# Feed-forward stage of a vision tower: flat groups of 512 tokens in place of images of 196

## What was changed

The 25,088 tokens of all images are taken as 49 groups of 512, four tokens to each of 128 partitions. `h0`, `r` and the output are laid out flat for this; the scratch tensor of the class tokens goes. `up` moves 512 columns per matmul. Its 192 rows are split into 128 and a remainder of 64; the high and low parts of the remainder are stacked in one tile of 128 rows, so that five matmuls stand for six. `down` moves the high and the low part of the weights side by side (384 columns) against the high part of the Gelu, and 192 against the low part; VectorE then adds the two halves of the result. ScalarE makes the Gelu twice, once rounded to fp32r, in place of a Gelu and a copy. The weights are split in a block ahead of the stage. GpSimd keeps the class tokens' `r` in the residual phase, and the experts phase normalises them itself; it also loads the second expert weights itself. Semaphores for the phases' maxima are shared.

```diff
+GROUP, SUB = 512, 4
...
+    N = p.B * S
+    groups = N // GROUP
...
+    w1a_hi, w1a_lo = (p.persistent(n, [128, FC * 128], F32R) for n in ("w1a_hi", "w1a_lo"))
+    w1b_hi, w1b_lo = (p.persistent(n, [128, FC * 128], F32R) for n in ("w1b_hi", "w1b_lo"))
+    w2hl = p.persistent("w2hl", [128, FC, 2, D], F32R)
...
+                act.wait_ge(weights_loaded, 64)
+                nc.scalar.copy(w1a_hi[:], w1[:, 0, :])
+                nc.scalar.copy(w1b_hi[:], w1[:, 1, :]).then_inc(high_ready, 1)
...
+        t1_hi, t1_lo = sb("f_t1_hi", [128, 2, GROUP], F32R), sb("f_t1_lo", [128, 2, GROUP], F32R)
+        t2_top, t2 = sb("f_t2_top", [128, GROUP], F32R), sb("f_t2", [128, 2, GROUP], F32R)
+        lower = sb("f_lower", [128, 1])
...
+        gT = sb("gT", [128, 3, GROUP])
...
+        ps_u, ps_o = ps("ps_u", [128, 3, GROUP]), ps("ps_o", [128, 2, 512])
...
+                    pool.wait_ge(ln_ready, done(g))
+                    nc.gpsimd.tensor_tensor(h[:, q].rearrange("p t e -> p (t e)"), h[:, q].rearrange("p t e -> p (t e)"),
+                                            b2[:], ALU.add).then_inc(hb_ready, 1)
...
+                def up(g, q):
+                    pe.wait_ge(t_split, done(g))
+                    for f in range(FC):
+                        if f >= 3:
+                            pe.wait_ge(gelu_ready, FC * g + f - 2)
+                        elif not is_first(g):
+                            pe.wait_ge(gelu_ready, FC * g + f - 2)
+                        cols = slice(f * 128, (f + 1) * 128)
+                        parts = ((w1a_hi, t1_hi), (w1a_lo, t1_hi), (w1a_hi, t1_lo), (w1b_hi, t2), (w1b_lo, t2))
+                        for i, (ws, xs) in enumerate(parts):
+                            mm = nc.tensor.matmul(ps_u[:, f % 3, :], ws[:, cols], xs[:, par, :],
+                                                  start=(i == 0), stop=(i == 4))
                         mm.then_inc(hidden_ready, 1)
...
+                def down(g, q):
                     par = q % 2
+                    pe.wait_ge(gT_split, FC * g + FC)
+                    for t in range(SUB):
+                        if t >= 2 or not is_first(g):
+                            pe.wait_ge(o_ready, 4 * g + t - 1)
                         for f in range(FC):
+                            toks = slice(t * 128, (t + 1) * 128)
+                            nc.tensor.matmul(ps_o[:, t % 2, 0:2 * D], gT_hi[:, par, f, toks],
+                                             w2hl[:, f].rearrange("p a e -> p (a e)"),
+                                             start=(f == 0), stop=False)
+                            mm = nc.tensor.matmul(ps_o[:, t % 2, D:2 * D], gT_lo[:, par, f, toks], w2hl[:, f, 0, :],
+                                                  start=False, stop=(f == FC - 1))
+                        mm.then_inc(down_ready, 1)
...
+                def body(g, q, left):
                     if left >= 2:
+                        turn_r(g + 2, (q + 2) % 4)
                     if left >= 1:
+                        up(g + 1, (q + 1) % 4)
                     if left >= 2:
+                        turn_ln(g + 2, (q + 2) % 4)
+                    down(g, q)
+
+                images(pe, groups, body, 5, 4, 4)
...
+                def copy_ln(g, q):
                     par = q % 2
+                    act.wait_ge(ln_turned, done(g))
+                    if not isinstance(g, int) or g >= 2:
+                        act.wait_ge(hidden_ready, FC * (g - 1))
+                    act.wait_ge(t_split, before(g))
+                    nc.scalar.copy(t1_hi[:, par, :], ps_l[:, 0, :])
+                    nc.scalar.activation(t2_top[:], ps_l[:, 1, :], ACT.Copy, scale=lower[:]).then_inc(t_hi_ready, 1)
+
+                def gelus(g, q):
                     par = q % 2
+                    for f in range(FC):
+                        act.wait_ge(hidden_ready, FC * g + f + 1)
+                        if f >= 3:
+                            act.wait_ge(gT_split, FC * g + f - 2)
+                        elif not is_first(g):
+                            act.wait_ge(gT_split, FC * g + f - 2)
+                        if f == 0 and (not isinstance(g, int) or g >= 2):
+                            act.wait_ge(down_ready, 4 * (g - 1))
+                        nc.scalar.activation(gT_hi[:, par, f, :], ps_u[:, f % 3, :], ACT.Gelu, bias=b1[:, f:f + 1])
+                        nc.scalar.activation(gT[:, f % 3, :], ps_u[:, f % 3, :], ACT.Gelu, bias=b1[:, f:f + 1]
+                                             ).then_inc(gelu_ready, 1)
...
+                def round_r(g, q):
                     par = q % 2
+                    dve.wait_ge(r_loaded[par], landed(g, par))
+                    dve.wait_ge(rn_ready, before(g))
                     for m in range(2):
+                        ins = nc.vector.tensor_scalar(rn16[:, m, :], r[:, par, m, :],
                                                       p.rmean[:, m:m + 1], p.rf[:, m:m + 1],
                                                       ALU.subtract, ALU.mult)
                     ins.then_inc(rn_rounded, 1)
+                    dve.wait_ge(rn_rounded, done(g))
+                    dve.wait_ge(rn_turned, freed(g))
+                    nc.vector.tensor_copy(rn[:, par], rn16[:]).then_inc(rn_ready, 1)
+
+                def norm(g, q):
                     par = q % 2
+                    marks.start(g)
+                    dve.wait_ge(rn_turned, done(g))
+                    dve.wait_ge(h0_loaded[q], landed4(g, q))
+                    hq = h[:, q].rearrange("p t e -> p (t e)")
+                    nc.vector.scalar_tensor_tensor(out=hq, in0=ps_r[:, 0:SUB * D],
+                                                   scalar=p.col("n_unit", 1), in1=hq,
                                                    op0=ALU.mult, op1=ALU.add).then_inc(h_ready, 1)
+                    dve.wait_ge(h_ready, done(g))
+                    for t in range(SUB):
+                        ins = nc.vector.bn_stats(stats[:, t, :], h[:, q, t, :])
+                    marks.add(ins)
+                    marks.wait()
+                    nc.vector.memset(idle[:], 0.0)
+                    for t in range(SUB):
+                        ins = nc.vector.bn_aggr(mv[:, par, t, :], stats[:, t, :])
+                    ins.then_inc(var_ready, 1)
+                    dve.wait_ge(rstd_ready, done(g))
+                    dve.wait_ge(ln_turned, freed(g))
+                    for t in range(SUB):
+                        nc.vector.tensor_scalar(ln[:, par, t, 0:D], h[:, q, t, :], mv[:, par, t, 0:1],
+                                                rstd[:, par, t:t + 1], ALU.subtract, ALU.mult)
+                        ins = nc.vector.tensor_scalar(ln[:, par, t, D:256], h[:, q, t, 128:D], mv[:, par, t, 0:1],
+                                                      rstd[:, par, t:t + 1], ALU.subtract, ALU.mult)
                     ins.then_inc(ln_ready, 1)
+
+                def split_ln(g, q):
+                    par = q % 2
+                    dve.wait_ge(t_hi_ready, done(g))
+                    nc.vector.tensor_tensor(t1_lo[:, par, :], ps_l[:, 0, :], t1_hi[:, par, :].bitcast(F32), ALU.subtract)
+                    nc.vector.tensor_tensor(t2[:, par, :], ps_l[:, 1, :], t2_top[:].bitcast(F32),
+                                            ALU.subtract).then_inc(t_split, 1)
+
+                def split_g(g, q):
+                    par = q % 2
+                    for f in range(FC):
+                        dve.wait_ge(gelu_ready, FC * g + f + 1)
+                        nc.vector.tensor_tensor(gT_lo[:, par, f, :], gT[:, f % 3, :], gT_hi[:, par, f, :].bitcast(F32),
+                                                ALU.subtract).then_inc(gT_split, 1)
+
+                def combine(g, q):
+                    par = q % 2
+                    dve.wait_ge(hb_ready, done(g))
+                    dve.wait_ge(out_stored[par], landed(g, par))
+                    for t in range(SUB):
+                        dve.wait_ge(down_ready, 4 * g + t + 1)
+                        nc.vector.tensor_tensor(o[:, par, t, :], ps_o[:, t % 2, D:2 * D], h[:, q, t, :],
+                                                ALU.add).then_inc(o_half, 1)
+                        dve.wait_ge(o_half, 4 * g + t + 1)
+                        nc.vector.tensor_tensor(o[:, par, t, :], ps_o[:, t % 2, 0:D], o[:, par, t, :],
+                                                ALU.add).then_inc(o_ready, 1)
...
+                def body(g, q, left):
                     if left >= 2:
+                        norm(g + 2, (q + 2) % 4)
                     if left >= 3:
+                        round_r(g + 3, (q + 3) % 4)
                     if left >= 1:
+                        split_g(g + 1, (q + 1) % 4)
+                    if left >= 2:
+                        split_ln(g + 2, (q + 2) % 4)
+                    combine(g, q)
+
+                images(dve, groups, body, 5, 4, 4)
...
```

(208 more changed lines are left out.)

218 lines of the change are left out of this document (63 added, 155 removed).

## The program it belongs to

```python
    h = _L0_tok_ref(x, L0_tok_W, L0_tok_b)
    h = h + _L0_attn_ref(_layernorm(h, axis=-1), L0_attn_w_in, L0_attn_w_out)   # ends: return fake_quant(rn)
    h = h + _L0_ffn_ref(_layernorm(h, axis=-1), ...)
    # in _L0_ffn_ref: tokens 0 to 5 of an image go through gated expert pairs, all others through
    patch_out = _gelu(patch_tokens @ moe0_W1 + moe0_b1) @ moe0_W2 + moe0_b2     # 192 -> 768 -> 192
```

## Baseline

| what | value |
|---|---|
| median time of three executions | 5659.01 us |
| profiled execution: span | 5660.2 us |
| PE busy / DVE busy / ACT busy / POOL busy, whole span | 3230.7 / 4790.9 / 3982.3 / 1576.2 us |
| PE busy in 4800 to 5000 us (feed-forward loop) | 190.79 of 200 us |
| DVE / ACT / POOL busy there | 131.62 / 102.62 / 78.78 us |
| matmuls whose line is in the feed-forward loop | L1429 `up`, L1441 `down`, L1402 and L1413 turns |

### Profiler output for the unedited kernel

One profiled execution on the slowest core, in us unless ns is written; L12 is line 12 of the kernel. 1 busy time (PEld: TensorE's weight loads), 2 busy tenths in 40 slices (PEclk: granted clock), 3 DMA queues, 4 the chain that ended last, 5 costly groups with the idle time before them and its releaser, 6 DMA issues. The chain is left out here.

```text
span 5660.2 us, 127403 instructions
## 1 busy us (share of the span) xinstructions
PE 3230.7 (57%) x35016; PEld 2720.1 (48%) x35016; DVE 4790.9 (85%) x8202; ACT 3982.3 (70%) x10319; POOL 1576.2 (28%) x2581
## 2 busy tenths in 40 slices
PE   7999973333211111111115888887630299999998
PEld 7999971111100000000004666665420299999998
DVE  6888869999999999999998999998469766666663
ACT  3444436766699999999997999998667455555553
POOL 6777750000000000000003666664000033333331
PEclk9999985555555555555555555555555599999999
DMA  6777767777422222222222444444877511111111
GB/s 183 220 223 222 222 180 182 179 178 178 114 67 65 65 68 67 65 65 67 67 63 90 130 132 130 131 129 145 239 219 209 160 54 54 52 53 54 54 54 33
DMA packets 432209, 687.78 MB, mean 122 GB/s; under 512 B 50764, under 2 KB 324112, under 8 KB 431952
## 3 DMA queue, kind: packets, MB, share of 16 engines
q1 hardware_dynamic: 413744, 610.30, 37.0%
q10 hardware_dynamic: 18432, 77.08, 5.2%
HBM read 377.10 MB, written 310.08 MB: 121 GB/s over the span
## 5 line engine op out<-in xcount | busy, mean ns | idle before, releaser
L732 ACT ACTIVATE ex<-n_out,sc 98x196 f32<-98x196 uint8 x3072 | 1361.1, 444 | 103.5 <-DVE n_out L770 103.4
L520 PE MATMUL ps_s<-qki_in 16*98 16x196 bf16 x3072 | 217.7, 380 | 1263.4 <-DVE n_out L770 1254.3
L520 PEld LDWEIGHTS ps_s<-qki_in 16*98 16x98 bf16 x3072 | 94.4, 173 | 1386.7 <-DVE n_out L770 1370.0
L770 DVE SCALAR_TENSOR_TENSOR n_out<-ps_s,sc,max 98x1568 uint8<-98x1568 f32 x384 | 710.9, 1851 | 13.7
L914 PE MATMUL ps_at<-identb,at 98*98 98x98 bf16 x6144 | 602.1, 285 | 177.2 <-DVE at L826 121.3
L914 PEld LDWEIGHTS ps_at<-identb,at 98*98 98x98 bf16 x6144 | 540.3, 198 | 317.7 <-DVE at L826 267.8
L758 DVE TENSOR_REDUCE rowmax<-ps_s 98x8 f32<-98x1568 f32 x384 | 683.7, 1780 | 3.2 <-PE ps_s L520 3.2
L644 DVE TENSOR_REDUCE peaks<-ps_s 98x1568 f32 (+1 forms) x384 | 652.1, 1780 | 13.3 <-PE ps_s L520 13.3
L1493 ACT ACTIVATE gT<-ps_u,b 128x196 f32<-128x196 f32 x768 | 284.0, 421 | 533.4 <-PE ps_u L1429 533.4
L868 ACT ACTIVATE c_ex<-n_in,sc 98x1568 f32<-98x1568 uint8 x384 | 601.6, 1605 | 34.0 <-DMA n_in<-scratch_n 30.4
L826 DVE TENSOR_SCALAR at<-c_ex,rowsum 98x196 bf16<-98x196 f32 x1920 | 604.7, 378 | 5.0 <-ACT c_ex L868 5.0
(11 more groups left out here) (192 smaller groups left out, 10593.5 us busy)
## 6 DMA issues: line engine op xcount, KB each, us to landing
xp<-in_x ACTq DMA_DIRECT2D x128, 588.0 KB, 4.4
scratch_n<-n_out SPq DMA_DIRECT2D x128, 450.2 KB
n_in<-scratch_n SPq DMA_DIRECT2D x128, 450.2 KB
scratch_qk<-qk SPq DMA_DIRECT2D x128, 294.0 KB, 5.0
qkf<-scratch_qk SPq DMA_DIRECT2D x512, 73.5 KB, 2.9
scratch_qki<-qki_out SPq DMA_DIRECT2D x128, 294.0 KB, 2.4
qki_in<-scratch_qki SPq DMA_DIRECT2D x128, 294.0 KB, 2.8
scratch_ctx<-cx SPq DMA_DIRECT2D x128, 294.0 KB, 2.7
```

Source lines behind the costliest of these rows:

```text
L520: mm = nc.tensor.matmul(ps[:, 2 * j + c, 0:S], qki[32 * j:32 * j + DH, g * S + c * P:g * S + (c + 1) * P], qki[32 * j:32 * j + DH, (G + g) ...
L732: ins = nc.scalar.activation(ex[:, (par + g) % 2, k * S:(k + 1) * S], n[:, par, g, k * S:(k + 1) * S], ACT.Exp, scale=p.col("neg_s_unit", ...
L770: nc.vector.scalar_tensor_tensor(out=n[:, par, g, :].rearrange("p (n s) -> p n s", s=S), in0=ps_s[:, slot, :, 0:S], scalar=p.col("neg_s_f" ...
```

## On the chip

Slower: a run takes 0.98% more time than it did.

The changed kernel takes 5715.3 us (median of four, 5712.8 to 5717.4) against 5658.8 us: a ratio of 1.0098 with a 95% interval of 1.0084 to 1.0112. It is slower by 1%, inside the range (5555 to 5750 us), but on the other side of "no change" from the forecast of 5645 us.

A forecast was written before the change was run, and what follows sets the result against it. TensorE bound the old stage; a 20.2 us chain of waits would bound each new group. 85 us saved, less 10, 8 and 5 for small costs and 49 for the clock, left 13: 5645 us, 8 in 10 between 5555 and 5750.

The forecast's parts named there:

- TensorE would get slack: Feed-forward stage: a group's matmuls and transposes need 13.8 to 16.5 us of TensorE, against 21.9 us before.
- the order of the waits decides: Feed-forward loop: VectorE sums after a later group's whole front, down's third sub-block waits for them, next front for down's end.
- a chain of 20.2 us: One group, residual sum through normalising, rounding, splits, Gelus, first sum, two sub-blocks and turning r; TensorE idle some 5 us.
- clock losses: Feed-forward loop: 1 us a group added for lower TensorE clock in part of the groups, 49 us in all.
- strongest counter-case: TensorE's clock halves after every group's 5 us idle: 3 us longer, 23.3 us a group, 5750 us; slower given 0.4.
- The small terms: Costs outside the groups: weights' own block about 10 us, second expert weights 8, r stored in halved pieces 5.
- The experts phase, put at 8 us more: Experts phase: the second expert weights are loaded in the open, costing 8 us.
- The weights' own block: Ahead of the feed-forward loop: weights are prepared in a block of their own, costing about 10 us.
- The store of `r` in halved pieces: Storing r in halved pieces costs 5 us.
- at the edges: Ahead of and behind the loop: weights' block 10 us, expert weights 8, halved stores of r 5; 23 us more.
- The stage between: The 49 groups: 990 us against 1075, 85 us less, with 49 us charged for the clock; 36 us shorter.

## Review

### Why the prediction was wrong

The kernel became 1% slower because a group of 512 tokens takes 23.4 us where the same tokens took 21.9 us before. Of the 23.4 us, 20.9 are a chain of waits: TensorE stands idle for 5.5 us in `down`, the second matrix product, until VectorE makes the first sums for the output, which its order puts behind the whole front of a later group. The other 2.5 us are the half clock that follows this idle time. With TensorE kept busy through the wait by useless matmuls the kernel took 5607.4 us, less than the 5658.8 us before the change; with VectorE's first two sums moved forward it took 5419.4 us.

- **That TensorE would get slack: right.** The estimate was 13.8 to 16.5 us of TensorE's time a group at the full clock, against 21.9 us for the same tokens before. With the sums early a group had 15.8 us of busy TensorE, and with GpSimd's sum cut as well TensorE was full at 98.6%. (The 8.4 us an image from which the 21.9 us come are right as 200 us / 1903 x 80; the product printed beside them, 0.100 us x 80, is 8.0.)
- **That the order of the waits decides, and which wait: right.** The forecast was a chain of 20.2 us with 5 us of TensorE idle in front of the third of `down`'s four sub-blocks. The trace has that wait, 5.5 us on average, and with the clock held up by useless matmuls the chain took 20.83 us. With VectorE's first two sums moved forward the kernel took 296 us less than the changed kernel. So VectorE's order is the main cause of the measured time: `down` has two buffers for its results, and waits for the sums that empty them.
- **The step that failed: 1 us a group for clock losses "in part of the groups".** In the trace around the wait the clock stood at 0.50 when work resumed and returned about 6 us later; the two sub-blocks behind the wait took 6.3 us. The half clock stood behind each of the 45 waits of 5.4 to 5.7 us, not behind part of them. With TensorE kept busy through the wait the kernel took 5607.4 us in place of 5715.3, and a group 20.9 us in place of 23.4. The loss is 2.5 us a group, as the mean of 45 groups. The prediction had priced this as its strongest counter-case (3 us a group, 23.3 us, 5750 us) and gave it too little weight, though it knew that an idle time of less than 4 us had brought the clock down behind the loop of before, and forecast a longer one. That its 23.3 us a group came so near the 23.4 measured is in part luck: the chain was 0.6 us longer than it says and the loss 0.5 us smaller. What the Trainium skill says in "TensorE: Matmul & The Clock Gate", section "HAM oscillation — how this bites in real kernels", is that a wait repeated in each turn of a loop can bring the clock down in each turn; the trace agrees, with 0.86 as the mean clock of the loop.
- **The chain itself was 0.6 us short.** From the residual sum to the end of normalising it took 6.1 us for 5.4, rounding `r` 2.9 for 2.5, and ScalarE's last three pairs of Gelus 3.4 for 3.9; the other links came within 0.2 us of the forecast. Rounding `r` took 1.00 + 1.88 us, since GpSimd's sum of 2.54 us held the cast. With that sum cut the cast took 0.42 us and the kernel 5613.9 us. The Trainium skill has it in "SBUF — State Buffer", section "SBUF: two separate sides": GpSimd and a VectorE op that uses two ports exclude each other for a whole instruction. The trace agrees: the held cast ends at 5011.07 us, 0.28 us behind GpSimd's sum.
- **The small terms.** The experts phase, put at 8 us more, took 8.7 more, but not for the reason given: none of the waits that the trace shows in the phase is for the expert weights. Its chain loads `h`, normalises and turns, and its first gate matmul stands 15.6 us behind the phase's first transfer (5630.24 to 5645.81), against 7.0 us before. The weights' own block, put at 10 us, cost about 2: from the maximum that ends the residual phase to the first turn of `r` it is 21.5 us against 19.4. The store of `r` in halved pieces, put at 5 us, cost nothing: the residual phase lasts 293.6 us between the maxima that bound it, against 294.2 us. That the first turn of `r` still starts 1.1 us earlier than before comes from the phases ahead of these, whose end lies anywhere between 4168 and 4182 us in the six profiled executions.
- **In sum:** at the edges 23 us more were put in and 7.6 came (1.1 less ahead of the loop, 8.7 more behind it), 15 us too much. The stage between was forecast 36 us shorter and came out 46.6 us longer, 83 us too little. In 45 groups, 1.5 us each for the clock and 0.6 us for the chain are 95 us of this; the loop's first and last groups, which are not steady, gave back about 12, which was not parted further. 83 - 15 = 68 us is the miss in the profiled executions, 70 us (5715 against 5645) that of the medians.

### What to carry to other kernels

When a change frees the engine that bounds a loop, follow the new chain of waits around one full turn, with each engine's program order, before counting the freed time as won; here moving two sums forward in VectorE's order turned a loss of 1% into a gain of 4%. If TensorE's forecast idle time is as long as one after which the same trace shows the half clock, charge the half clock in every turn as the likeliest case; here it came in all 45 turns with a wait above 5 us. When a buffer's writer waits, look first at where its reader stands in the other engine's order: here two buffers were enough once they were emptied early. Whether a third buffer would have done the same was not run.

### What the runs showed of the hardware

- Useless matmuls made the kernel faster: 21 of them in each wait of 5.4 us took the kernel from 5715.3 to 5607.4 us, because the granted clock stayed at 1.00.
- Behind waits of 5.4 to 5.7 us in the loop the clock came back 3.2 to 6.4 us after work had resumed, against about 10 us at the start of the experts phase of the kernel before.
- The half clock can come after the wait is over. With GpSimd's sum cut, behind the wait of 3.85 us that ends at 5009.12 us, the clock was 1.00 for the first 1.2 us of work, then 0.50, and 1.00 again 4.6 us after work had resumed.
- The hold between VectorE and GpSimd goes both ways: beside VectorE's two roundings of `r`, GpSimd's sum over 4 elements a partition took 0.89 us, and ended as they did (5001.36 against 5001.29 us); GpSimd's sum `vare`, as small, took 0.20 us with VectorE idle.
